# A recurrent two-block kernel whose four compute engines get a new order of instructions

## The edit

The same helpers are called with the same arguments on TensorE, VectorE, ScalarE and GpSimd, in another order, in `opening`, `turn` and `closing` of each of the four. No helper, buffer, semaphore count or transfer is changed. Below are the parts for GpSimd's turn, ScalarE's turn (its first half) and closing, TensorE's turn around `spread_b` and `spread_c` of states 8 to 15 of chunk 1, and a few calls of VectorE's turn. The lists that the cuts leave out are reordered in the same way.

```diff
@@ -798,66 +798,65 @@
...
             def turn(row, last):
 
                 l0_product(row, 1, wave); l0_out(row, 1, wave); expert_product(row, 0); expert_product(row, 1)
-                expert_low(row, 0); expert_low(row, 1); expert_product(row, 2); expert_low(row, 2)
-                expert_product(row, 3); head_product(row); expert_product(row, 4); expert_low(row, 3)
+                expert_low(row, 0); expert_low(row, 1); expert_product(row, 2); head_product(row)
+                expert_low(row, 2); expert_product(row, 3); expert_product(row, 4); expert_low(row, 3)
...
@@ -1202,129 +1201,129 @@
...
             def turn(row, last):
...
-                ffn_task(row + 1, 0, 1); decay(row, 17); ffn_high(row + 1, 0, 0); ffn_task(row + 1, 0, 2)
-                ffn_high(row + 1, 0, 1); ffn_task(row + 1, 0, 3); expert_gate(row, 0); ffn_high(row + 1, 0, 2)
-                ffn_high(row + 1, 0, 3); ffn_task(row + 1, 0, 4); decay(row, 18); decay(row, 19)
-                ffn_task(row + 1, 0, 5); ffn_high(row + 1, 0, 4); ffn_task(row + 1, 0, 6); decay(row, 20)
-                decay(row, 21); decay(row, 22); split_input(row + 1, 1); ffn_high(row + 1, 0, 5); c_copy(row, 20)
-                ffn_task(row + 1, 0, 7); decay(row, 23); ffn_high(row + 1, 0, 6); decay(row, 24)
-                ffn_high(row + 1, 0, 7); c_copy(row, 22); ffn_task(row + 1, 0, 8); ffn_task(row + 1, 0, 9)
-                decay(row, 25); ffn_high(row + 1, 0, 8); ffn_high(row + 1, 0, 9); decay(row, 26)
...
+                expert_silu(row, 7); decay(row, 16); expert_high(row, 6); expert_high(row, 7)
+                ffn_task(row + 1, 0, 0); ffn_task(row + 1, 0, 1); decay(row, 17); ffn_high(row + 1, 0, 0)
+                ffn_task(row + 1, 0, 2); ffn_high(row + 1, 0, 1); expert_gate(row, 0); ffn_high(row + 1, 0, 2)
+                ffn_task(row + 1, 0, 3); ffn_task(row + 1, 0, 4); ffn_high(row + 1, 0, 3); decay(row, 18)
+                ffn_high(row + 1, 0, 4); decay(row, 19); ffn_task(row + 1, 0, 5); ffn_task(row + 1, 0, 6)
+                decay(row, 20); decay(row, 21); ffn_high(row + 1, 0, 5); c_copy(row, 20); ffn_task(row + 1, 0, 7)
+                decay(row, 22); decay(row, 23); decay(row, 24); ffn_high(row + 1, 0, 6); ffn_high(row + 1, 0, 7)
+                c_copy(row, 22); ffn_task(row + 1, 0, 8); ffn_high(row + 1, 0, 8); ffn_task(row + 1, 0, 9)
+                ffn_high(row + 1, 0, 9); decay(row, 25); decay(row, 26); decay(row, 27); ffn_task(row + 1, 0, 10)
...
             def closing(b):
 
                 expert_square(b, 0); expert_root(b, 0); head_square(b, 1); head_root(b, 1); expert_silu(b, 0)
-                head_affine(b, 1); head_b16(b, 1); gate_exp(b, 0); softplus(b, 1); expert_silu(b, 1)
-                expert_silu(b, 2); decay(b, 16); expert_high(b, 0); expert_high(b, 1); expert_silu(b, 3)
-                decay(b, 17); decay(b, 18); expert_silu(b, 4); expert_high(b, 2); expert_high(b, 3); c_copy(b, 17)
-                expert_silu(b, 5); decay(b, 19); decay(b, 20); expert_high(b, 4); expert_silu(b, 6); decay(b, 21)
-                c_copy(b, 19); decay(b, 22); expert_silu(b, 7); expert_high(b, 5); expert_square(b, 1)
...
+                head_affine(b, 1); gate_exp(b, 0); head_b16(b, 1); expert_silu(b, 1); softplus(b, 1)
+                expert_square(b, 1); expert_silu(b, 2); expert_high(b, 0); decay(b, 16); expert_high(b, 1)
+                expert_silu(b, 3); expert_high(b, 2); decay(b, 17); expert_silu(b, 4); c_copy(b, 17); decay(b, 18)
+                expert_high(b, 3); expert_silu(b, 5); decay(b, 19); expert_high(b, 4); expert_silu(b, 6)
+                c_copy(b, 19); decay(b, 20); expert_silu(b, 7); decay(b, 21); decay(b, 22); expert_high(b, 5)
...
@@ -1737,169 +1736,169 @@
...
-                ffn_half(row + 1, 0, 15, 0); ffn_half(row + 1, 0, 14, 0); ffn_half(row + 1, 0, 14, 1)
-                spread_c(row, 1, 10); ffn_half(row + 1, 0, 15, 1); spread_b(row, 1, 11); spread_c(row, 1, 11)
-                ffn_half(row + 1, 0, 16, 0); ffn_half(row + 1, 0, 16, 1); spread_b(row, 1, 12)
-                ffn_half(row + 1, 0, 17, 0); ffn_half(row + 1, 0, 17, 1); spread_c(row, 1, 12)
-                ffn_half(row + 1, 0, 19, 0); spread_b(row, 1, 13); ffn_half(row + 1, 0, 18, 0)
-                spread_c(row, 1, 13); ffn_half(row + 1, 0, 18, 1); spread_b(row, 1, 14)
-                ffn_half(row + 1, 0, 19, 1); spread_c(row, 1, 14); ffn_half(row + 1, 0, 20, 0)
-                spread_b(row, 1, 15); ffn_half(row + 1, 0, 20, 1); spread_c(row, 1, 15)
-                ffn_half(row + 1, 0, 21, 0); ffn_half(row + 1, 0, 22, 0); ffn_half(row + 1, 0, 21, 1)
...
+                ffn_half(row + 1, 0, 13, 0); spread_b(row, 1, 10); spread_c(row, 1, 9)
+                ffn_half(row + 1, 0, 13, 1); ffn_half(row + 1, 0, 14, 0); ffn_half(row + 1, 0, 14, 1)
+                spread_c(row, 1, 10); ffn_half(row + 1, 0, 15, 0); ffn_half(row + 1, 0, 15, 1)
+                spread_b(row, 1, 11); ffn_half(row + 1, 0, 16, 0); spread_c(row, 1, 11)
+                ffn_half(row + 1, 0, 16, 1); spread_b(row, 1, 12); ffn_half(row + 1, 0, 17, 0)
+                ffn_half(row + 1, 0, 17, 1); ffn_half(row + 1, 0, 19, 0); spread_b(row, 1, 13)
+                spread_c(row, 1, 12); ffn_half(row + 1, 0, 18, 0); ffn_half(row + 1, 0, 18, 1)
+                spread_c(row, 1, 13); spread_b(row, 1, 14); ffn_half(row + 1, 0, 20, 0); spread_c(row, 1, 14)
+                ffn_half(row + 1, 0, 19, 1); spread_b(row, 1, 15); ffn_half(row + 1, 0, 20, 1)
+                ffn_half(row + 1, 0, 21, 0); spread_c(row, 1, 15); ffn_half(row + 1, 0, 21, 1)
+                ffn_half(row + 1, 0, 22, 0); lf_average(row, 1); ffn_half(row + 1, 0, 22, 1); lf_variance(row, 1)
...
@@ -2354,100 +2353,99 @@
...
                 expert_scale(row, 7); expert_sum(row, 0); ffn_task(row + 1, 0, 0); state_input(row, 1, 0)
                 ffn_task(row + 1, 0, 1); state_scan(row, 1, 0); ffn_task(row + 1, 0, 2); state_output(row, 1, 0)
-                ffn_task(row + 1, 0, 3); state_input(row, 1, 1); state_scan(row, 1, 1); state_output(row, 1, 1)
-                state_input(row, 1, 2); ffn_task(row + 1, 0, 4); state_scan(row, 1, 2); ffn_task(row + 1, 0, 5)
+                state_input(row, 1, 1); ffn_task(row + 1, 0, 3); state_scan(row, 1, 1); ffn_task(row + 1, 0, 4)
+                state_output(row, 1, 1); state_input(row, 1, 2); state_scan(row, 1, 2); ffn_task(row + 1, 0, 5)
```

More of the change, by code:

```diff
@@ L827, in turn @@
[L827 to L831, removed]
@@ new lines, in turn @@
+                state_sum(row, 1, 15); ffn_task(row + 1, 0, 20); ffn_task(row + 1, 0, 21)
+                ffn_task(row + 1, 0, 22); l0_low(row + 1, 1); ffn_task(row + 1, 0, 23); expert_product(row, 8)
+                expert_product(row, 9); expert_low(row, 8); l0_product(row + 1, 0, wave); l0_out(row + 1, 0, wave)
+                expert_product(row, 10); expert_low(row, 9); expert_product(row, 11); expert_low(row, 10)
+                expert_product(row, 12); expert_low(row, 11); expert_product(row, 13); expert_low(row, 12)
@@ new lines, in closing @@
+                expert_product(b, 6); expert_low(b, 5); expert_product(b, 7); state_sum(b, 1, 4)
+                state_sum(b, 1, 5); expert_low(b, 6); state_sum(b, 1, 6); state_sum(b, 1, 7); expert_low(b, 7)
+                state_sum(b, 1, 8); state_sum(b, 1, 9); state_sum(b, 1, 10); state_sum(b, 1, 11)
+                state_sum(b, 1, 12); state_sum(b, 1, 13); state_sum(b, 1, 14); state_sum(b, 1, 15)
+                expert_product(b, 8); expert_low(b, 8); expert_product(b, 9); expert_product(b, 10)
@@ L862, in _ @@
+                expert_low(b, 9); expert_product(b, 11); expert_low(b, 10); expert_low(b, 11)
+                expert_product(b, 12); gated_out(b, 0); expert_low(b, 12); expert_out(b, 0); expert_product(b, 13)
+                expert_product(b, 14); expert_low(b, 13); expert_product(b, 15); expert_low(b, 14)
+                expert_low(b, 15); gated_out(b, 1); expert_out(b, 1)
             l0_low(0, 0)
@@ new lines, in opening @@
+                l0_square(1, 0); ffn_task(0, 1, 9); ffn_high(0, 1, 8); decay(0, 0); decay(0, 1); ffn_high(0, 1, 9)
+                decay(0, 2); l0_std(1, 0); ffn_task(0, 1, 10); ffn_high(0, 1, 10); ffn_task(0, 1, 11)
+                carry_state(0, 0); ffn_high(0, 1, 11); carry_state(0, 1); ffn_task(0, 1, 12); decay(0, 3)
+                carry_state(0, 2); decay(0, 4); ffn_high(0, 1, 12); ffn_task(0, 1, 13); ffn_high(0, 1, 13)
+                decay(0, 5); decay(0, 6); carry_state(0, 3); decay(0, 7); ffn_task(0, 1, 14); c_copy(0, 4)
@@ new lines, in turn @@
+                ffn_high(row + 1, 0, 11); decay(row, 28); ffn_task(row + 1, 0, 12); ffn_task(row + 1, 0, 13)
+                ffn_high(row + 1, 0, 12); ffn_high(row + 1, 0, 13); ffn_task(row + 1, 0, 14)
+                ffn_task(row + 1, 0, 15); ffn_high(row + 1, 0, 14); decay(row, 29); ffn_high(row + 1, 0, 15)
```

(101 more changed lines are left out.)

517 lines of the change are left out of this document (197 added, 320 removed).

## What the kernel has to compute

```python
xn = _layernorm(x, axis=-1)
s = _L0_attn_ref(xn, ...)           # two wavelet levels, linear attention, layer norm
g = _silu(_L0_ffn_ref(xn, ...))     # 256 -> 1024 -> 1024 -> 1024 -> 256: silu gate, then two gelu layers
x = x + s * g
xn = _layernorm(x, axis=-1)
s = _L1_attn_ref(xn, ...)           # selective state space, 16 states over 1024 steps, then a 256-1024-256 gelu layer
g = _silu(_L1_ffn_ref(xn, ...))     # 8 experts, all computed, top 2 weighted
x = x + s * g

# inside _L1_attn_ref, for each step in time:
dA = jnp.exp(d_t[:, :, None] * A)
dBx = d_t[:, :, None] * b_t[:, None, :] * x_t[:, :, None]
h = dA * h + dBx
y = jnp.einsum('bhn,bn->bh', h, c_t)
```

## Baseline

| | before |
|---|---|
| median time of 3 runs | 1682.33 us |
| profiled execution, its own time | 1689.71 us |
| its span in the trace | 1688.0 us |
| TensorE busy (mean granted clock 0.954) | 1446.5 us, 86% |
| VectorE busy | 1270.5 us, 75% |
| ScalarE busy | 1148.5 us, 68% |
| GpSimd busy | 934.1 us, 55% |
| chain that ended last | TensorE 50%, VectorE 17%, GpSimd 11%, ScalarE 11%, issue 10%, DMA 1% |

### One profiled run, no edit

One profiled execution on the slowest core, in us unless ns is written; L12 is line 12 of the kernel. 1 busy time (PEld: TensorE's weight loads), 2 busy tenths in 40 slices (PEclk: granted clock), 3 DMA queues, 4 the chain that ended last, 5 costly groups with the idle time before them and its releaser, 6 DMA issues.

```text
span 1688.0 us, 16227 instructions
## 1 busy us (share of the span) xinstructions
PE 1446.5 (86%) x5425; PEld 632.1 (37%) x5425; DVE 1270.5 (75%) x1565; ACT 1148.5 (68%) x1525; POOL 934.1 (55%) x483
## 2 busy tenths in 40 slices
PE   4988798877999898987999989887799978867987
PEld 1443343333444344432444334343244433422333
DVE  2855997759867996767967799665996689569962
ACT  3528875568758886558765798555775878658854
POOL 2243482378608656077743685317870666629865
PEclk8999998999999999989999999899999999989999
DMA  8010002001200101001020010200102000110000
GB/s 189 22 38 1 26 0 88 25 1 38 99 15 0 63 1 76 37 0 36 28 88 1 0 63 1 88 25 1 38 31 83 0 9 5 57 56 0 1 0 25
DMA packets 12580, 57.12 MB, mean 34 GB/s; under 512 B 1978, under 2 KB 2002, under 8 KB 8530
## 3 DMA queue, kind: packets, MB, share of 16 engines
q1 hardware_dynamic: 11682, 49.79, 8.0%
q0 software_dynamic: 816, 6.30, 1.7%
HBM read 53.98 MB, written 7.36 MB: 36 GB/s over the span
## 4 chain that ended last, share of the span: by engine, by line
PE 50%; DVE 17%; POOL 11%; ACT 11%; issue 10%; DMA 1%; POOLq 0%; DVEq 0%; SPq 0%; ACTq 0%
PE psf L1454 8%; DVE st L2175 6%; PE psu L1624 6%; PE psy L1609 5%; PE psf L1351 3%; DVE psu L2158 3%; ACT L877 3%; PE psy L1702 3%; PE psu L1351 3%; PE psu L1727 3%; POOL gate L775 2%; PE psf L1432 2%; POOL gx L751 2%; POOL g2p L729 2%; PE psy L1476 2%
## 5 line engine op out<-in xcount | busy, mean ns | idle before, releaser
L877 ACT ACT_TABLE_LOAD x266 | 341.3, 1283 | 60.5 <-PE psu L1727 20.4
L751 POOL TENSOR_TENSOR gx<-gx,sy 128x1024 f32<-128x1024 f32 x120 | 289.5, 2412 | 63.0 <-DVE sy L2192 58.3
L775 POOL TENSOR_TENSOR gate<-gate,lin 128x1024 f32<-128x1024 f32 x56 | 134.7, 2410 | 238.4 <-DVE lin L2298 206.8
L1454 PE MATMUL psf<-g1p,h2w 128*128 128x512 f16 x768 | 178.0, 381 | 1.2 <-ACT tf L944 1.2
L1076 ACT ACTIVATE da<-delta,aneg 128x512 f32<-128x512 f32 x256 | 167.8, 712 | 0.9
L2158 DVE TENSOR_TENSOR psu<-so,psu 128x1024 f32<-128x1024 f32 x128 | 156.6, 1224 | 3.4 <-PE psu L1571 1.4
L729 POOL TENSOR_TENSOR g2p<-tf,g2p 128x512 fp32r<-128x512 f32 x64 | 87.5, 1372 | 129.1 <-ACT g2p L967 129.0
L2175 DVE TENSOR_TENSOR_SCAN st<-da,carry,psu 128x512 f32<-128x512 f32 x128 | 156.7, 1266 | 1.5
L2175 DVE TENSOR_TENSOR_SCAN st<-da,psu 128x512 f32<-128x512 f32 x128 | 149.1, 1206 | 9.0 <-ACT carry L1091 5.9
L782 POOL TENSOR_TENSOR alo<-gate,ahi 128x1024 f16<-128x1024 f32 x60 | 131.0, 2195 | 25.1 <-ACT ahi L1176 24.8
L724 POOL TENSOR_TENSOR hp<-tf,hp 128x512 f16<-128x512 f32 x64 | 74.4, 1170 | 112.0 <-ACT hp L956 112.0
(11 more groups left out here) (356 smaller groups left out, 3085.6 us busy)
## 6 DMA issues: line engine op xcount, KB each, us to landing
mw<-in_mlp_w SPq DMA_DIRECT2D x6, 2048.0 KB, 8.0
wf<-in_wf SPq DMA_DIRECT2D x7, 1024.0 KB, 6.0
mw<-in_mlp_w SPq DMA_DIRECT2D x6, 1024.0 KB, 10.0
xn<-in_x SPq DMA_DIRECT2D x8, 512.0 KB, 5.3
xr<-in_x SPq DMA_DIRECT2D x8, 512.0 KB, 3.5
out<-outc SPq DMA_DIRECT2D x8, 512.0 KB, 3.5
spill<-kept SPq DMA_DIRECT2D x3, 1030.0 KB, 4.0
back<-spill SPq DMA_DIRECT2D x3, 1030.0 KB, 5.1
```

What stands on the lines that cost most here:

```text
L751: pool.tensor_tensor(out, chunk(gx, c), sy[:, n % 2], ALU.add).then_inc(y_acc.sem, 1)
L775: pool.tensor_tensor(gate_at(x), gate_at(x), lin_at(b, x)[:], ALU.mult).then_inc(af_done.sem, 1)
L877: act.preload_act_table_set(name)
L1454: last = pe.matmul(banks[m], w[:, t, cols], src[:, half, t], start=(t == 0 and half == 0), stop=(t == KF - 1 and half == 1))
```

## Measured

Run time went down by 0.97%.

| | old lists | new lists |
|---|---|---|
| median, 11 runs each | 1684.61 us | 1671.47 us (1668.43 to 1678.32) |
| ratio | | 0.9903, 95% interval 0.9883 to 0.9924 |
| profiled execution, its own time | 1689.71 us | 1678.32 us |
| granted TensorE clock, mean of the timed runs | 0.956 (63 runs beside the experiments) | 0.967 (11 runs) |

By the medians the kernel became 13.1 us faster (0.78%); the ratio of 0.9903 is 0.97%, some 16 us. So the gain is 13 to 16 us. The profiled execution of the new lists is the slowest of its eleven runs. From its page: the span, the busy times, the chain that ended last, and ScalarE's table loads, which answer to the earlier trace rows.

What follows compares the result with a forecast made beforehand. TensorE, busy 1446.5 of 1688.0 us, was taken as the bound, with 241.5 us idle the most any order could free. 1682.3 - 3 - 6.5 = 1672.8, rounded to 1673 us, between 1653 and 1697 us.

Steps and rivals of the forecast that it cites:

- fewer spreads block the queue, 6.5 us: TensorE's queue: spreads of B and C stand farther apart; a tenth of 129.7 us stops blocking, 13 us, half counted.
- The four waits that were to fall by a tenth: TensorE's queue: spreads of B waiting for scans (54.6, 32.6 us), of C for products (26.3, 16.2 us), 129.7 us together.
- 16 loads fewer, valued by their share in the chain, 3 us: ScalarE: 16 of 266 table loads saved, 20.5 us; the chain holds 51 of 341.3 us, so about 3 us.
- The way to the other side: VectorE's scan starved by half of 128 B spreads coming 0.4 us later: 17 us lost, 1699 us; slower by over 0.3%: 0.26.
- The closing: ScalarE's closing: four more table loads where little else covers them, holding the gain down; no size of its own.

## Afterwards

### Why the prediction came out as it did

The prediction was 1673 us with a range of 1653 to 1697 us, from a gain of 9.5 us: 6.5 us because fewer spreads of B and C would block TensorE's queue, and 3 us from 16 table loads fewer. Measured were 1671.47 us, a gain of 13 to 16 us (by the medians and by the ratio of 0.9903). Direction and range held. The terms did not, and that the sum came within 2 us of the measured time is luck.

**The main cause** is that the new orders of the four engines fit one another and let TensorE, the busiest of them, wait less for GpSimd; a higher TensorE clock adds a smaller part. That the orders count as a set is shown: in the turns, TensorE's new list alone took 1724.18 us and those of ScalarE and VectorE alone 1723.03 us, some 2% more than the old ones, while all four together gave 0.9943 of the old time, and 0.9903 with opening and closing. Where the set gains is read from traces: with the new lists (but for one swap that left the time as it was, at 0.989) TensorE's matmuls wait 27.3 us for GpSimd, against 42.2 and 42.4 us in two traces of the old lists. Of these 15 us, 4 to 7 come back as longer waits for ScalarE, 67.6 us against 63.4 and 60.2. No run changed GpSimd's waits alone, so this share is not tried apart.

**The clock.** The mean granted clock of TensorE is 0.956 in 63 runs of the old lists (0.949 to 0.963) and 0.967 in 11 runs of the new. With the lower of its two levels (1.2 and 2.4 GHz) at half of full speed, that is 2 x 0.044 x 1687 = 148 us at the lower level before and 2 x 0.033 x 1670 = 110 us after. The same matmuls take less time: TensorE is busy 1434.4 us, against 1446.5 and 1448.8 us. But these 12 to 14 us don't all come off the end. Among runs of the same lists, 0.01 more of clock goes with only 5.0 us less of time (75 runs of the old lists) or 5.9 us (the eleven of the new), so the 0.011 are worth 5 to 7 us, an estimate from that scatter. And with 20 table loads put back into the new lists the clock stayed at 0.965, TensorE was busy 1437.9 us, and the time was 0.9988 of the old one. The Trainium skill, in "TensorE: Matmul & The Clock Gate", section "Part 1: The HAM clock gate (the "warmup" mystery)", says that a gate sets the rate by how busy the engine has been; the trace agrees in so far as a gap of 2.85 us, where there had been 1.20 us, was followed by eight matmuls in 2.55 us instead of 1.90.

**Step "fewer spreads block the queue, 6.5 us": failed.** The four waits that were to fall by a tenth sum to 132.5 us after, 129.7 us before. With TensorE's new list alone in the turns the spreads of B waited 110.1 us for scans instead of 87.2. The spreads stand elsewhere, but they wait for the same scans.

**Step "16 loads fewer, valued by their share in the chain, 3 us": the count held, the valuation failed.** The loads fell from 266 to 250, as counted from the lists. But a share of the chain is no price: taking 20 loads out of the old lists, with no call moved, gave a ratio of 0.9995, and putting 20 into the new ones took it from 0.9903 to 0.9988, some 14 us. In the old lists TensorE's matmuls waited as long for ScalarE without the 20 loads (60.0 us) as with them (63.4 and 60.2 us). In the new ones ScalarE is close behind, and 20 loads raise that wait from 67.6 to 77.8 us: one pair, put back ahead of one decay in each turn, made the wait for the next gelu 1.65 us longer in the second turn, with a fall of the clock after it, and each of the three stages 2.9 to 3.4 us longer for 2.57 us of loads. So the saved loads are a condition of the gain and not its source: with 20 loads put back the idle time of TensorE goes from 234.6 to 244.2 us. The Trainium skill, in "ScalarE: Activation LUTs", section "Table sets: the hidden batching unit", advises to batch calls by set; in this kernel the advice pays only together with the new orders of the other engines. The Trainium skill gives, in "ScalarE: Activation LUTs", section "What ACT_TABLE_LOAD costs", some 1283 ns for a load, as the loads here took, and some 1380 ns of drain with every switch; in this kernel's trace no such drain is seen, as the call behind a load of 1.28 us that starts at 826.40 us starts at 827.69 us.

**Steps missing: the clock and the waits for GpSimd.** The prediction read 241.5 us of idle time as all that any order could free without shorter instructions. An order did shorten instructions, by 12 to 14 us in sum. The profile of before held the hint: a clock of 0.954 is 2 x 0.046 x 1688 = 155 us at the lower level. And among the waits only those of the spreads had a term; those for GpSimd, which fell by 15 us, had none.

**The way to the other side**, a VectorE starved by late spreads (1699 us): it shows where TensorE's list alone is new. There VectorE's wait for spreads of B rose from 1.4 to 12.5 us, within a loss of 37 us; with the whole set it is 5.6 us. With the new lists of ScalarE and VectorE alone it is 2.7 us, so that loss came another way. The price was low: the 0.4 us of a piece is the length of a spread (0.38 us), and the groups of eight matmuls that stand between the spreads take 1.89 us.

**The closing**, with its four loads more, was said to hold the gain down. That wasn't tried by itself. From its first decay to the end it took 170.6 us in the trace of the new lists and 173.8 us in that of the old ones, so no loss is seen there.

What stays open: how the gain splits, as neither the clock nor the waits for GpSimd were changed alone, and why the clock falls less often. At one place that every turn passes, the gaps just ahead are the same in old and new (0.59 and 1.4 us), yet the next eight matmuls take 5.37 us in the old and 3.67 us in the new, and undoing the local swap of an averaging and a projection changed nothing. What decides it wasn't found.

### What to carry to other kernels

When the busiest engine is at 86% and its granted clock under 1, count two things that an order can free: its idle time, and part of the time that it works at the lower clock. Half of that time is the most; here 0.01 of clock, 34 us at the lower level, went with 5 to 6 us of the whole time. Add up the waits of the busiest engine by the engine that ends them: the waits that were forecast didn't fall, and those for another engine did. Price an instruction that is saved by whether another engine waits behind it there, not by its share in the chain; the same 20 loads were worth nothing in one order and 14 us in another. Lists of engines that feed each other are one object: parts of a good set were 2% slower than the old set.

### What the runs showed of the hardware

A gap on TensorE can be paid twice where the clock falls after it: a pair of loads of 2.57 us together lengthened a stage by up to 3.4 us, by 1.65 us of waiting and a stretch of slower matmuls (eight in 2.55 us instead of 1.90). Over the whole run the second part didn't show: the granted clock was 0.967 with and without these pairs. Gaps of the same size (0.59 and 1.4 us) were followed by a fall in one order and not in the other. A table load took 1283 ns on average, and ScalarE's next call could start 0.01 us behind it.
